# A selective scan over 32 blocks: two passes of a loop against one program with written engine orders

**Profile.** How to read it: one execution, slowest core, us unless ns; L and a number is a source line. 1 busy time by engine, 2 the same in 40 slices (tenths; PEclk the granted TensorE clock), 3 DMA queues, 4 the chain that set the end, 5 groups by cost and what they waited for, 6 DMA issues and landing times. The chain is left out here.

```text
span 29999.3 us, 298830 instructions
## 1 busy us (share of the span) xinstructions
PE 25443.4 (85%) x77888; PEld 11839.0 (39%) x77888; DVE 24680.5 (82%) x27784; ACT 20429.8 (68%) x37544; POOL 22319.8 (74%) x9894
## 2 busy tenths in 40 slices
PE   8888888888888888888888888888888888888888
PEld 3344333443334433344333443334433344333443
DVE  6899868998689986899868998689986899868998
ACT  4677646776467764677646776467764677646776
POOL 3789737897378973789737897378973789737897
PEclk8999989999899998999989999899998999989999
DMA  0111101111011110111101111011110111101111
GB/s 8 50 58 59 47 8 50 58 59 46 8 50 58 59 46 8 50 58 59 47 8 50 58 58 46 9 50 58 59 46 8 50 58 59 46 8 50 58 59 46
DMA packets 844587, 1330.46 MB, mean 44 GB/s; under 512 B 226177, under 2 KB 243457, under 8 KB 839681
## 3 DMA queue, kind: packets, MB, share of 16 engines
q1 hardware_dynamic: 842752, 1309.85, 14.4%
HBM read 1241.87 MB, written 67.63 MB: 44 GB/s over the span
## 5 line engine op out<-in xcount | busy, mean ns | idle before, releaser
L1650 PE MATMUL ps<-arena,ident 128*128 128x512 f32 x24576 | 12199.0, 617 | 0.0
L1871 DVE TENSOR_TENSOR_SCAN arena<-ps,arena 128x512 f32<-128x512 f32 x6912 | 8630.8, 1271 | 274.7 <-ACT ps L1731 270.3
L1554 POOL TENSOR_TENSOR arena<-arena 128x1536 f32<-128x1536 f32 x2320 | 8003.7, 3450 | 577.0 <-DVE arena L1871 572.8
L1871 DVE TENSOR_TENSOR_SCAN arena<-arena,ps 128x512 f32<-128x512 f32 x5376 | 6690.7, 1272 | 124.4 <-ACT arena L1731 77.1
L1650 PEld LDWEIGHTS ps<-arena,ident 128*128 128x128 f32 x24576 | 4425.3, 198 | 3849.8 <-issue 3637.8
L1731 ACT ACTIVATE ps<-arena 128x512 f32<-128x512 f32 x6912 | 4748.2, 687 | 1580.5 <-DVE arena L1871 1559.8
L1815 POOL TENSOR_TENSOR arena<-arena 128x1536 f32<-128x1536 f32 x1536 | 5308.8, 3456 | 604.4 <-ACT arena L1702 604.3
L1848 DVE TENSOR_TENSOR arena<-arena,ps 128x512 f32<-128x512 f32 x6144 | 4106.3, 668 | 810.4 <-issue 660.5
L1668 PE MATMUL ps<-ident,scaled 128*128 128x128 f32 x21504 | 3431.9, 287 | 1559.7 <-DVE arena L1871 1270.7
L1668 PEld LDWEIGHTS ps<-ident,scaled 128*128 128x128 f32 x21504 | 2691.7, 147 | 4676.3 <-DVE arena L1871 2938.0
L1715 ACT ACTIVATE scaled<-arena,cols 128x384 f32<-128x384 f32 x7168 | 3970.2, 601 | 259.5 <-PE ps L1668 256.5
(11 more groups left out here) (186 smaller groups left out, 32584.9 us busy)
## 6 DMA issues: line engine op xcount, KB each, us to landing
arena<-rows SPq DMA_DIRECT2D x3904, 256.0 KB, 3.3
spare<-rows SPq DMA_DIRECT2D x520, 256.0 KB, 3.4
arena<-x SPq DMA_DIRECT2D x16, 1536.0 KB, 13.3
x<-arena SPq DMA_DIRECT2D x16, 1536.0 KB, 10.7
arena<-x SPq DMA_DIRECT2D x64, 384.0 KB, 8.5
out<-arena SPq DMA_DIRECT2D x64, 384.0 KB, 3.0
rows<-xd SPq DMA_DIRECT2D x264, 64.0 KB, 1.6
arena<-L_conv_fc_w SPq DMA_DIRECT2D x16, 576.0 KB, 5.2
```

The lines of the kernel that those rows point to most:

```text
L1554: return nc.gpsimd.tensor_tensor(three(dbu[:, no % DB, :]), du[:, par, :, :], each, ALU.mult)
L1650: nc.tensor.matmul(m.ps[:, t, :], m.ident[:, :], x, start=False, stop=(no == order.last_sum(b, t))).then_inc(at["y_mm"], 1)
L1871: nc.vector.tensor_tensor_scan(flip(hs[:, g % HS, here]), flip(decays), flip(adds), carry[:, k, N2 * n + t:N2 * n + t + 1], ALU.mult, ALU. ...
```

**Old kernel.**

| what | before |
|---|---|
| time, median of 3 | 30007.13 us (30000.19 to 30013.74) |
| profiled execution: time, span | 30000.86 us, 29999.3 us |
| busy of the span: PE / DVE / ACT / POOL | 85% / 82% / 68% / 74% |
| 6000 to 6250 us, inside a scan, busy of 250 us: PE / DVE / ACT / POOL | 219.90 / 243.29 / 203.76 / 233.50 us |
| 5750 to 6000 us, with the change of pass | 214.86 / 225.49 / 191.57 / 215.58 us |
| granted TensorE clock in these two stretches | 0.98, 0.95 |

**Computes.**

```python
x_dbl = jnp.einsum('bkdl,kcd->bkcl', xs, x_proj_weight)
dts, Bs, Cs = jnp.split(x_dbl, [R, R + N], axis=2)
dts = jnp.einsum('bkrl,kdr->bkdl', dts, dt_projs_weight)
A = -jnp.exp(A_logs).reshape(4, Din, N)
delta = jax.nn.softplus(dts + dt_projs_bias[None, :, :, None])
def step(h, inp):
    u_l, d_l, B_l, C_l = inp
    dA = jnp.exp(d_l[..., None] * A)
    dBu = d_l[..., None] * B_l[:, :, None, :] * u_l[..., None]
    h = dA * h + dBu
    y = jnp.sum(h * C_l[:, :, None, :], axis=-1)
    return (h, y)
...
out_y = jnp.moveaxis(ys, 0, -1) + xs * Ds.reshape(4, Din)[None, :, :, None]
```

**Patch.** The first program and the loop of two passes become one program of 32 blocks, all eight blocks of a direction one after another. Each engine's instructions for a block are written out in an order of their own, with work of the block behind (`past`) and the block ahead among them. VectorE's product with C is one instruction of 1536 columns, in place in the state buffer, of which there are six for five; the ring of three products goes. The states whose C product is GpSimd's change, and state 14 becomes the eighth turned one. The term with D, before three VectorE products over the whole sample that were stored in y, is now a matmul with a diagonal matrix that opens the sum of each block of the first direction.

```diff
-POOL_C = (0, 1, 3, 5, 7, 9, 11, 13)
-TURNED = (1, 3, 5, 7, 9, 11, 13)
-PER = 4
-HS = 5
+POOL_C = (0, 2, 4, 6, 7, 9, 11, 13)
+TURNED = (1, 3, 5, 7, 9, 11, 13, 14)
+DVE_C = tuple(n for n in range(NS) if n not in POOL_C)
+PLAIN = tuple(n for n in range(NS) if n not in TURNED)
+BLOCKS = NT * K4
+HS = 6
...
-    with nc.Fori(0, NT // PER) as turn:
-        with Stage(nc, *names, repeats=True) as sems, nc.Block() as block:
+    with Stage(nc, *names) as sems, nc.Block() as block:
...
+            def times_c(b, n):
+                if not exists(b):
+                    return
+                g = NS * b + n
+                dve.wait_ge(at["scanned"], N2 * (g + 1))
+                dve.wait_ge(at["saved"], g + 1)
+                dve.wait_ge(at["c_mm"], nth(b, n, DVE_C) + 1)
+                out = three(hs[:, g % HS, :])
+                each = m.ps[:, CB:CB + 1, :].broadcast_to([128, N2, T])
+                nc.vector.tensor_tensor(out, out, each, ALU.mult).then_inc(at["hc_ready"], 1)
...
+            for b in range(-1, BLOCKS + 1):
+                past, ahead = b - 1, b + 1
+                scan(b, 0, 0)
+                scan(b, 0, 1)
+                scan(b, 0, 2)
+                scan(b, 1, 0)
+                times_c(past, 15)
+                scan(b, 1, 1)
...
+            def take_old(b, t):
+                if not exists(b):
+                    return
+                if b:
+                    pe.wait_ge(at["y_out"], N2 * (b - 1) + t + 1)
+                if b < NT:
+                    pe.wait_ge(at["skip_out"], N2)
+                    nc.tensor.matmul(m.ps[:, t, :], skip[:, t, :], block_of(b, xc, t), start=True, stop=False)
+                else:
+                    nc.tensor.matmul(shaped(b, m.ps[:, t, :]), m.ident[:, :], block_of(b, y, t), start=True, stop=False)
...
+            for b in range(-1, BLOCKS + 1):
+                past, ahead = b - 1, b + 1
+                add_up(past, 11, 2)
+                rows_of(ahead, 0)
+                spread_c(past, 15)
+                rows_of(ahead, 1)
+                turn_back(b, 1, 0)
+                turn_back(b, 1, 1)
+                add_up(past, 14, 1)
...
```

More of the change, by code:

```diff
@@ L1269, in _ @@
                     nc.vector.tensor_copy(xa[:, c, i * T:(i + 1) * T], m.ps[:, n % 8, :]).then_inc(dve_taken, 1)
[L1272 to L1277 removed]
+POOL_C = (0, 2, 4, 6, 7, 9, 11, 13)
+TURNED = (1, 3, 5, 7, 9, 11, 13, 14)
+DVE_C = tuple(n for n in range(NS) if n not in POOL_C)
+PLAIN = tuple(n for n in range(NS) if n not in TURNED)
+SUMS = ((1, 0, 2, 3, 4, 5, 6, 8, 7, 9, 10, 11, 12, 13, 15, 14),
+        (1, 0, 3, 2, 5, 6, 4, 7, 8, 9, 10, 11, 12, 14, 15, 13),
+        (1, 0, 3, 2, 4, 5, 8, 7, 6, 9, 12, 10, 11, 13, 14, 15))
+BLOCKS = NT * K4
 RB = 3
@@ L1319, in scan_weights @@
     return (xpw, dtw, aneg, dtb, dsk), loads
[L1322 to L1348, removed]
 def selective_scan(m, xc, y, weights, rows):
@@ L1364, in selective_scan @@
     hs = m.take(HS, N2 * T)
-    hc = m.take(3, T)
     dbu = m.take(DB, N2 * T)
@@ L1375, in selective_scan, with block_of @@
     b_cols = m.cols
+    skip = y[:, :, L - 128:]
     IN, CB, AH = 3, 6, 7
-    def block_of(k, v, t, i):
+    def block_of(b, v, t):
+        k, i = divmod(b, NT)
         i = (NT - 1 - i) if k >= 2 else i
         if k % 2 == 0:
-            return v[:, t:t + 1, bass.ds(i * T, T)].rearrange("p a t -> p (a t)")
+            return v[:, t, i * T:(i + 1) * T]
         wide = T // H
-        return v.rearrange("p t (h w) -> p t w h", w=W)[:, t:t + 1, bass.ds(i * wide, wide), :].rearrange("p a w h -> p (a w) h")
@@ L1386, in shaped, with states, bank @@
-    def shaped(k, v):
-        return v if k % 2 == 0 else v.rearrange("p (w h) -> p w h", h=H)
+        return v.rearrange("p t (h w) -> p t w h", w=W)[:, t, i * wide:(i + 1) * wide, :]
+    def shaped(b, v):
+        return v if b // NT % 2 == 0 else v.rearrange("p (w h) -> p w h", h=H)
     def three(v):
         return v.rearrange("p (t l) -> p t l", t=N2)
+    def states(b, n, t):
+        return hs[:, (NS * b + n) % HS, t * T:(t + 1) * T]
+    def bank(b, n, t):
+        return m.ps[:, IN + t, :]
@@ L1392, in selective_scan @@
     B_IN = [f"b_in_{i}" for i in range(RB)]
     C_IN = [f"c_in_{i}" for i in range(RC)]
[L1394 to L1436, removed]
-                                              m.ident[:, :])
-            ins.then_inc(at["turn_mm"], 1)
@@ L1440, in act_ahead @@
[L1440 to L1473, removed]
@@ new lines, in selective_scan, with nth, summed @@
+    Y_MM = [f"y_mm_{t}" for t in range(N2)]
+    names = ("filled", "ds_summed", "exped", "negated", "skip_out", "xd_mm", "hi_out", "xd_out", "rest_done", "mid_out", "low_done",
+             "parts_out", "dl_mm", "sp_act", "sp_dve", "sp_pool", "kept", "turn_mm", "turn_out", "da_ready", "db_ready", "scanned",
+             "saved", "c_mm", "hc_ready", "hp_ready", "scaled_out", "back_mm", *B_IN, *C_IN, *Y_MM, "y_out")
+    def nth(b, n, which):
+        return len(which) * b + which.index(n)
+    def summed(b, n, t):
+        return NS * b + SUMS[t].index(n) + 1
@@ L1494, in act_ahead, with take_turned @@
                 ins.then_inc(at["sp_act"], 1)
[L1496 to L1508, removed]
+            def take_turned(b, j):
+                if not exists(b):
+                    return
+                act.wait_ge(at["turn_mm"], (N4 + 1) * b + j + 2)
+                if j < 0:
+                    if b > 1:
+                        act.wait_ge(at["scaled_out"], N4 * len(TURNED) * (b - 1))
+                    ins = nc.scalar.copy(b_cols[:, b % 2, :, :], m.ps[:, AH, 0:N4 * NS].rearrange("p (j n) -> p j n", n=NS))
+                else:
+                    if b:
+                        act.wait_ge(at["scaled_out"], N4 * len(TURNED) * b)
+                    ins = nc.scalar.copy(turned[:, j, :], m.ps[:, AH, 0:D2])
+                ins.then_inc(at["turn_out"], 1)
@@ new lines, in decay @@
+            def decay(b, n, t):
+                if not exists(b):
+                    return
+                v = N2 * (NS * b + n) + t
+                if v == 0:
+                    act.wait_ge(at["negated"], 1)
+                if n == 0:
+                    act.wait_ge(at["sp_pool"], 3 * (N2 * b + t) + 2)
+                if n in TURNED:
+                    if NS * b + n >= HS:
+                        act.wait_ge(at[Y_MM[t]], summed(*ring(b, n), t))
+                    out = states(b, n, t)
+                else:
+                    if v >= N2:
+                        act.wait_ge(at["scanned"], v - N2 + 1)
+                    out = bank(b, n, t)
+                nc.scalar.activation(out, delta[:, b % 2, t, :], ACT.Exp,
+                                     scale=aneg[:, b // NT, t, n:n + 1]).then_inc(at["da_ready"], 1)
@@ new lines, in scale @@
+            def scale(b, n, j):
+                if not exists(b):
+                    return
+                no = nth(b, n, TURNED)
+                if no:
+                    act.wait_ge(at["back_mm"], N2 * no)
+                if n == TURNED[0]:
+                    act.wait_ge(at["turn_out"], (N4 + 1) * b + j + 2)
+                nc.scalar.activation(scaled[:, j, :], turned[:, j, :], ACT.Copy,
+                                     scale=b_cols[:, b % 2, j, n:n + 1]).then_inc(at["scaled_out"], 1)
@@ new lines, in save, with give_y @@
+            def save(b, n):
+                if not exists(b):
+                    return
+                k, g = b // NT, NS * b + n
+                last = 0 if k >= 2 else T - 1
+                act.wait_ge(at["scanned"], N2 * (g + 1))
+                nc.scalar.copy(carry[:, k, N2 * n:N2 * (n + 1)], three(hs[:, g % HS, :])[:, :, last]).then_inc(at["saved"], 1)
+            def give_y(b, t):
+                if not exists(b):
+                    return
+                act.wait_ge(at[Y_MM[t]], NS * (b + 1))
+                nc.scalar.copy(block_of(b, y, t), shaped(b, m.ps[:, t, :])).then_inc(at["y_out"], 1)
@@ new lines, in _ @@
+            nc.scalar.preload_act_table_set(LN_EXP)
+            nc.scalar.activation(aneg, aneg, ACT.Exp).then_inc(at["exped"], 1)
+            act.wait_ge(at["ds_summed"], K4 - 1)
+            for t in range(N2):
+                nc.scalar.activation(skip[:, t, :], m.ident[:, :], ACT.Copy, scale=dsk[:, 0, t:t + 1]).then_inc(at["skip_out"], 1)
+            act.wait_ge(at["exped"], 1)
+            nc.scalar.mul(aneg, aneg, -1.0).then_inc(at["negated"], 1)
+            for b in range(-1, BLOCKS + 1):
+                past, ahead = b - 1, b + 1
+                decay(b, 1, 0)
+                scale(b, 1, 3)
+                save(b, 0)
+                decay(b, 1, 1)
+                decay(b, 1, 2)
+                decay(b, 2, 0)
+                scale(b, 3, 0)
+                scale(b, 3, 1)
+                scale(b, 3, 2)
+                keep_rows(ahead)
+                scale(b, 3, 3)
+                decay(b, 2, 1)
+                decay(b, 2, 2)
+                decay(b, 3, 0)
+                high(ahead)
```

(303 more changed lines are left out.)

556 lines of the change are left out of this document (304 added, 252 removed).

**Estimate beforehand.** The prediction took VectorE to set the scan's pace and subtracted 100 us (restart), 205 us (wide product) and 400 us (waiting) from 30007 us, giving 29300 us, range 28800 to 29900 us.

**After the run.** New time over old: 0.9565, so faster.

The changed kernel takes 28700.7 us (28696.3 to 28711.9, 4 runs) against 30005.4 us before: a ratio of 0.9565, interval 0.9549 to 0.9582, 1305 us or 163 us a sample.

The account below looks back on a forecast made before the run.

Parts of the forecast that it names:

- VectorE sets the pace of the scan: Inside the scan VectorE is the pacing engine: 77.9 us a block, of which 73.5 us are its own instructions.
- Waits inside the scan: VectorE waits about 4 us a block, 1040 us in all; buffers, products in place and written orders remove 40%, 400 us.
- The change of pass: VectorE's 12.58 us wait where the second half of the program starts goes away, 100 us over 8 samples.
- The wide product: VectorE's C product: one of about 1.64 us replaces three totalling 1.74 us, 0.8 us a block, 205 us over 256 blocks.
- The diagonal matmul for D: Removes three long VectorE products a sample, which mostly run while the first rows are made; counted as nothing.
- The eighth turned state stays off VectorE's path: 12 more transposes add about 1.9 us a block of TensorE, off VectorE's path while TensorE still has room.
- the case feared: Rival: TensorE, held to one written order, becomes the pace, adding 490 us, about 30400 us; chance of slower 0.12.

**Why the prediction was wrong.**

The prediction was 29300 us (28800 to 29900); 28700.7 us were measured. The direction and the pacing engine were right. Two terms were sized too small, one of them far, and of the 600 us between forecast and result they make up 374 and 165.

All figures "a sample" are from the second of the eight samples, and the scan stage is the time from its first scan's start to the end of its last product with C.

**VectorE sets the pace of the scan: right.** Its working time in the scan stage was 2354.7 of 2495.2 us a sample before and is 2308.5 of 2339.6 us now.

**Waits inside the scan, put at 1040 us in all, of which six buffers, products in place and written orders were to remove 40% (400 us): the step that failed, by its size.** VectorE's idle time in the stage fell from 140.5 to 31.1 us a sample. Without the 12.6 us at the change of pass that is 96.8 us, 774 us over eight samples, 76% of what was there. The 40% was a guess: the prediction had the sum of the waits but had not asked what they waited for. 101 of the 140 us stood before VectorE's products with C, 89 of them at two states of each block, and they ended 0.1 us after TensorE had spread the row C over the partitions, a matmul of 0.38 us that stood behind sums or transposes. With that one matmul moved earlier in TensorE's order in the kernel before, and nothing else, the kernel took 29358 us, 637 us less than the kernel before timed beside it (29995 us).

In the changed kernel 6.2 of these 101 us a sample are left, some 755 us less over eight samples: this is the main cause of the measured outcome, more than half of the 1305 us. There the waits went another way. Measured from the third scan of its state, the matmul ends later than before (4.9 us after it to 1.1 us ahead, medians of the eight states, where it was 2.0 to 5.8 us ahead), but VectorE's product with C stands two to six scans further on in VectorE's own order and finds the row ready. This is read from the orders and the traces. No run put the product back to its scan, and the sixth buffer, which may be what makes room for the later product, was not tried by itself. The remaining waits changed less: 9.6 us a sample before the small corrections went, and those before the first scan of state 1 grew from 7.9 to 20.7 us; neither was isolated.

**The change of pass, 100 us: right in kind, small in size.** With one pass of 32 blocks alone the kernel before took 29819 us, 176 us less than without that change. Its idle time fell by 20.3 us a sample, 7.7 more than the 12.6, so that some 60 of the 774 us above belong here. Together with the earlier row C it took 29213 us, 798 us less: the two add.

**The wide product, 205 us: right for the product, but not all of the working time.** By the traces VectorE's products with C held it 447.7 us a sample and hold it 422.2 us, 204 us over eight samples. With three products of 512 columns, still in place, the changed kernel took 28943 us, 242 us more, all of it working time (32.8 us a sample) and none of it waiting. VectorE's whole working time, though, fell by 46.2 us a sample, 370 us, and the prediction had no term for the rest. Most of that rest, 15.2 us a sample, lies in the scans: one holds VectorE 1.178 us where it was 1.184 us when the next instruction follows at once, and 1.26 to 1.27 us when the next one has to wait, which happens 53 times a sample and not 127. Why the first of these fell is open.

**The diagonal matmul for D, nothing: nearly right.** From the start of the last accumulation of the convolution before it (4675.8 us before, 4504.5 us after) to the first scan it was 46.3 us and is 37.8 us, 8.5 us a sample, 68 us. How much of that is D's products and how much the missing boundary between two programs was not tested.

**The eighth turned state stays off VectorE's path: right, and in these orders it is needed.** TensorE's busy time in a stretch of 250 us of the scan rose from 220 to 232 us, and VectorE waited less, so the case feared, TensorE becoming the pace at about 30400 us, didn't come. With state 14 turned no more and its product with B made by GpSimd, the changed kernel took 29423 us, and 29146 us with that product at a better place in GpSimd's order: the new orders have no room for a ninth product of this kind.

The sum as measured, from the second sample times eight: waits 774 us, change of pass 101 us in VectorE's idle time, working time 370 us, together 1245 us. Added up over all eight samples the scan stages are 1265 us shorter (18718 us where they were 19983 us) and all the rest of the execution 40 us, so that part of the 68 us gained ahead of the first scans is lost again elsewhere.

**What to carry to other kernels.**

Before a share is put on "waiting", list the waits of the pacing engine by the instruction before which they stand, and look in the other engines' timelines for what ended just before each; here two places of a block held most of them. There are then two ways out, and each was seen here. The short instruction that the pacing engine needs can go earlier in its own engine's order, even on an engine that is 85% busy (637 us by that alone). Or the instruction that needs it can go further back in the pacing engine's order, behind work that is ready, if the buffers allow it. When an order is written for a given amount of work, putting 3.5 us a block back on an engine with a few microseconds of slack cost 2.8 us a block at one place and 1.7 us at another: where it is put decides how much.

**What the runs showed of the hardware.**

In the profile, a wait that one engine has for another's matmul was labelled "issue" or with an earlier scan, not with the matmul: of 101 us before the C products only 0.4 us were put down to TensorE, where the start times put 100.2 us down to one matmul. VectorE paid 64 ns for each instruction of 512 columns more, though back-to-back products overlap by some 0.08 us in their rows. TensorE kept a granted clock of 0.99 of full speed in a stretch where it was busy 232 of 250 us, and 0.98 at 220 us before.
